# Batch 0's rows of maxima put in place by matmuls and copies, loads put behind later sends, and moves in the last batch and step

## The diff under test

For batch 0 alone, VectorE writes the split maxima into a padded tile, whose first 8 columns of each unit are ones and whose last 16 are zeros (GpSimd fills these), and eight matmuls against the identity put the rows into partitions 96 and up of PSUM; ScalarE copies them from there into q_st in two halves, and no transfer is made. Batch 0's first scores for the exponential go ahead of batch 1's first scores for the maxima, ten warming matmuls go, and the low parts of group 3 come between the maxima of batch 1. SyncE's sends of groups 2 and 3 wait for batch 2's stacks, and the feed-forward loads go behind the stacks of batches 4 and 5. VectorE's wait for group 3's sends moves from batch 1 to batch 2. The last batch gets three warming matmuls. The last batch's power for the layernorm goes behind the first sum of shared units on GpSimd, its layernorm behind unit 3 of step 0. In the last step the leftovers of step 6 are done one to two units earlier, with all of its end inside the step.

```diff
-WARM_FIRST, WARM_SPLITS, WARM_STACK, WARM_ROWS = 7, 3, 6, 10
+WARM_FIRST, WARM_SPLITS, WARM_STACK, WARM_LAST = 7, 3, 6, 3
...
-        mT_first = banks[0:2 * H, 0, 0:S]
+        mT_first = [banks[ROWS_QK:P, n, :] for n in range(2)]
+        m_pad = probs[1][:, 0:TB * U * 32].rearrange("p (t u c) -> p t u c", t=TB, u=U)
...
             stacks_in(2)
+            sp.wait_ge(st_in[2], 16 * (1 + HU))
             group_to_dram(2)
             group_to_dram(3)
-            sp.dma_start(down_w[:, 0:E, :], exp_Wdown.rearrange("e h i -> h e i")).then_inc(fw_in, 16)
...
-            for dst, src in ((rout_b, router_b), (rout_gb, gate_bias), (norm_all, norm_w)):
-                sp.dma_start(dst[:], src.rearrange("(o c) e -> o c e", o=1).broadcast_to((P, C, src.shape[1]))).then_inc(fw_in, 16)
+            def down_weights_in():
+                sp.dma_start(down_w[:, 0:E, :], exp_Wdown.rearrange("e h i -> h e i")).then_inc(fw_in, 16)
...
+            def router_weights_in():
+                sp.dma_start(part_signs[0:BIAS_ROWS, :], signs_c).then_inc(fw_in, 16)
...
             for b in range(B - 1):
                 m_rows_in(sp, b + 1)
                 if b + NST < B:
                     if b + NST in (4, 6):
                         sp.wait_ge(rows_out[(b + NST) // 2], 16 * 3)
                     stacks_in(b + NST)
+                if b == 1:
+                    down_weights_in()
+                if b == 2:
+                    router_weights_in()
...
+            pool.memset(m_pad, 0.0).then_inc(pad_set, 1)
+            pool.wait_ge(pad_set, 1)
+            pool.memset(m_pad[:, :, :, 0:ROWS_MAX - ROWS_QK], 1.0).then_inc(pad_set, 1)
...
             batch(B - 1, 1, False, True)
-            rstd(B - 1)
...
+                if s == 0:
+                    rstd(B - 1)
...
-                    if e == 2 and s:
+                    if e == (0 if s + 1 == len(steps) else 2) and s:
                         rms(s - 1)
-            rstd_end(NG - 2)
+                    if e == 3 and s + 1 == len(steps):
+                        rstd_end(NG - 2)
             for half in range(2):
...
-                if b:
+                if b > 1:
                     for u in range(U):
-                        act.wait_ge(m_in[(b - 1) % NST][u], 16 * ((b - 1) // NST + 1))
-                act.copy(m_rows[:], mT_bank if b else mT_first).then_inc(mT_copied, 1)
+                        act.wait_ge(m_in[(b - 1) % NST][u], rows_sent(b - 1))
+                act.copy(m_rows[:], mT_bank).then_inc(mT_copied, 1)
...
-            copy_m(0)
-            m_rows_in(act, 0)
+            act.wait_ge(mT_done, 1)
+            for half, done in ((0, m_placed), (1, mT_copied)):
+                rows = mT_first[half][0:ROWS_EXP - ROWS_QK, :].rearrange("p (u t) -> p u t", u=2)
+                act.copy(q_st[0][ROWS_QK:ROWS_EXP, 2 * half:2 * half + 2, :], rows).then_inc(done, 1)
...
-                    if u == 3 and s:
+                    if u == (2 if s + 1 == len(steps) else 3) and s:
...
-                hi, lo = (m_split[:].rearrange("p t (u c j) -> p t u c j", c=2, j=HU)[:, :, :, c, :] for c in range(2))
+                if b:
+                    hi, lo = (m_split[:].rearrange("p t (u c j) -> p t u c j", c=2, j=HU)[:, :, :, c, :] for c in range(2))
+                else:
+                    dve.wait_ge(pad_set, 2)
+                    first = ROWS_MAX - ROWS_QK
+                    hi, lo = (m_pad[:, :, :, first + HU * c:first + HU * c + HU].bitcast(F32R) for c in range(2))
...
+                    if b == 0 and k == 2:
+                        qk_low(3)
                     if k == 1 and behind > 1:
+                        if b == 2:
+                            dve.wait_ge(rows_out[3], 16 * 3)
                         layernorm(b - 2)
...
-            qk_low(3)
             batch(0, 0, False)
-            dve.wait_ge(rows_out[3], 16 * 3)
...
-            layernorm(B - 1)
...
+                    if s == 0 and u == 3:
+                        layernorm(B - 1)
...
-                        behind(s - 1, {5: 6, 6: 7}.get(u, u if u < 4 else 4))
+                        behind(s - 1, {1: 2, 2: 3, 3: 6, 4: 7}.get(u, 0))
+                        if u == 5:
+                            end(s - 1)
...
-                if half == 0:
-                    end(len(steps) - 2)
...
-                if b == 1 and k == 0:
-                    pe.wait_ge(mT_copied, 1)
+                if b == 1 and k < 2:
+                    pe.wait_ge((m_placed, mT_copied)[k], 1)
...
-                pe.wait_ge(m_in[p][u], 16 * (b // NST + 1))
+                if b:
+                    pe.wait_ge(m_in[p][u], rows_sent(b))
+                else:
+                    pe.wait_ge((m_placed, mT_copied)[u // 2], 1)
+                if n == 0:
+                    pe.wait_ge(qkl_done, 2 * 3)
...
+                    pe.wait_ge(qkl_done, 2 * NG)
...
+            def transpose_first_m():
+                pe.wait_ge(m_lo, 1)
+                for u in range(U):
+                    for t in range(TB):
+                        at = S * (u % 2) + P * t
+                        last = pe.matmul(mT_first[u // 2][:, at:at + P], m_pad[:, t, u, :], ident[:], start=True, stop=True, skip_group_check=True, tile_position=(0, ROWS_QK))
...
+                if first:
+                    scores_for_exp(b, 0)
                 maxima(0)
                 if last:
                     transposes(0)
@@ -1367,7 +1418,9 @@
                 maxima(1, 2)
                 if not first:
                     transpose_o(b - 1, 1 - p, 0)
-                scores_for_exp(b, 0)
+                    scores_for_exp(b, 0)
+                if last:
+                    keep_warm(WARM_LAST, ident_bf[:], 1)
...
-            transpose_m(0)
-            keep_warm(WARM_ROWS, ident_bf[:], 1)
-            pe.wait_ge(qkl_done, 2 * NG)
```

More of the change, by code:

```diff
@@ L231, in program @@
         mT_copied = sem("mT_copied")
+        m_placed = sem("m_placed")
+        pad_set = sem("pad_set")
         m_in = [[sem(f"m_in{p}{u}") for u in range(U)] for p in range(NST)]
@@ L358, in program, with rows_sent @@
         steps = [(g, rnd) for rnd in range(C) for g in range(NG)]
+        def rows_sent(b):
+            return 16 * (b // NST + (b % NST > 0))
         def m_rows_in(eng, b):
@@ L447, in _ @@
             stacks_in(2)
+            sp.wait_ge(st_in[2], 16 * (1 + HU))
             group_to_dram(2)
             group_to_dram(3)
-            sp.dma_start(down_w[:, 0:E, :], exp_Wdown.rearrange("e h i -> h e i")).then_inc(fw_in, 16)
[L452 to L460, removed]
-            for dst, src in ((rout_b, router_b), (rout_gb, gate_bias), (norm_all, norm_w)):
-                sp.dma_start(dst[:], src.rearrange("(o c) e -> o c e", o=1).broadcast_to((P, C, src.shape[1]))).then_inc(fw_in, 16)
+            def down_weights_in():
+                sp.dma_start(down_w[:, 0:E, :], exp_Wdown.rearrange("e h i -> h e i")).then_inc(fw_in, 16)
+                sp.dma_start(down_w[:, E, :], share_Wdown).then_inc(fw_in, 16)
+                sp.wait_ge(fw_zero, 2)
+                for n in range(2):
+                    sp.dma_start(down_b[3 * E + n:3 * E + n + 1, :], share_bdown.rearrange("(o d) -> o d", o=1)).then_inc(fw_in, 16)
+                for n in range(3):
+                    sp.dma_start(down_b[E * n:E * n + E, :], exp_bdown).then_inc(fw_in, 16)
+            def router_weights_in():
+                sp.dma_start(part_signs[0:BIAS_ROWS, :], signs_c).then_inc(fw_in, 16)
+                sp.dma_start(before[:], before_c).then_inc(fw_in, 16)
+                sp.dma_start(rout_w[:], router_W.rearrange("c h e -> h c e")).then_inc(fw_in, 16)
+                for dst, src in ((rout_b, router_b), (rout_gb, gate_bias), (norm_all, norm_w)):
+                    sp.dma_start(dst[:], src.rearrange("(o c) e -> o c e", o=1).broadcast_to((P, C, src.shape[1]))).then_inc(fw_in, 16)
             for b in range(B - 1):
@@ L1272, in transpose_m @@
                 wait(pe, ot_copied, 4 * b - 2)
-                bank = mT_bank if b else mT_first
                 for t in range(TB):
-                    last = pe.transpose(bank[:, P * t:P * t + P], m_split[:, t, :].bitcast(F32), ident[:])
+                    last = pe.transpose(mT_bank[:, P * t:P * t + P], m_split[:, t, :].bitcast(F32), ident[:])
+                last.then_inc(mT_done, 1)
+            def transpose_first_m():
[4 more added lines that the diff above has]
+                        last = pe.matmul(mT_first[u // 2][:, at:at + P], m_pad[:, t, u, :], ident[:], start=True, stop=True, skip_group_check=True, tile_position=(0, ROWS_QK))
                 last.then_inc(mT_done, 1)
@@ L1434, in _ @@
                     project_v(2 + i // 2, range(2 * (i % 2), 2 * (i % 2) + 2))
-            transpose_m(0)
-            keep_warm(WARM_ROWS, ident_bf[:], 1)
-            pe.wait_ge(qkl_done, 2 * NG)
+            transpose_first_m()
             pe.wait_ge(v_copied, NG)
```

## The computation

```python
def _layernorm(x, axis=-1, eps=1e-05): ...

# x is (8, 256, 128) float32; 16 heads of 8; 6 experts, the best 2 weigh; 2 rounds
def attention(x):
    q, k, v = (x @ Wq + bq), x @ Wk, x @ Wv            # split into heads
    scores = einsum('bhqd,bhkd->bhqk', q, k) / sqrt(8)
    scores = scores - slopes[head] * positions[key]
    attn = softmax(where(causal, scores, -1e9))
    return einsum('bhqk,bhkd->bhqd', attn, v) @ Wo + bo

def ffn(xf):                                            # (2048, 128)
    for j in range(2):
        gate = xf @ router_W[j] + router_b[j]
        weights = softmax of gate over the 2 best of gate + gate_bias[j], 0 elsewhere
        h = einsum('nh,ehi->eni', xf, exp_Wup) + exp_bup
        h = silu(einsum('eni,eij->enj', h, exp_Wg) + exp_bg) * h
        combined = einsum('ne,enh->nh', weights, einsum('eni,eih->enh', h, exp_Wdown) + exp_bdown)
        s = xf @ share_Wup + share_bup                  # 2 shared units
        s = silu(s @ share_Wg + share_bg) * s
        y = xf + combined + (s @ share_Wdown + share_bdown).sum(axis=1)
        xf = y * rsqrt(mean(y * y) + 1e-6) * norm_w[j]
    return xf

x = _layernorm(x + attention(x))
x = _layernorm(x + ffn(x))
```

## Baseline

| what | value |
|---|---|
| time, median of three runs | 335.97 us (335.01 to 336.1) |
| the profiled execution | 336.67 us, its span 334.9 us |
| busy: TensorE, VectorE, GpSimd, ScalarE | 305.8, 229.2, 168.4, 146.9 us |
| chain that ended last | TensorE 62%, issue 11%, VectorE 9%, SyncE's queue 5%, GpSimd 4%, DMA 3%, ScalarE 3% |
| moved by DMA in 46 to 48 and 48 to 50 us | 369 and 261 GB/s |
| granted TensorE clock in 54 to 56, 56 to 58, 58 to 60, 60 to 62, 62 to 64 us | 0.68, 0.50, 0.50, 0.61, 1.00 |
| sends of groups 2 and 3 to memory | 3 of each, 3 MB in all |

### One profiled run, no edit

The page is one execution under the profiler, slowest core; times in us unless marked ns, Lnnn a source line. Parts: engine busy times, 40 slices in busy tenths (PEclk is TensorE's granted clock), DMA queues, the critical chain, the costliest instruction groups (busy, mean ns, idle before and its releaser), DMA issues.

```text
span 334.9 us, 6320 instructions
## 1 busy us (share of the span) xinstructions
PE 305.8 (91%) x2222; PEld 243.0 (73%) x2237; DVE 229.2 (68%) x534; ACT 146.9 (44%) x297; POOL 168.4 (50%) x251
## 2 busy tenths in 40 slices
PE   7999995989999999989979999999999999999860
PEld 3867554757666676767668888889888888878750
DVE  3567753587877878757767368495766859656676
ACT  3633452445654565566532353533445353162400
POOL 4950251755554453574164371754727265483844
PEclk9999997899999999998998999999999999999985
DMA  6767694111203030000605014060401405032102
GB/s 187 219 197 263 212 348 96 30 52 47 79 21 100 5 96 6 3 5 3 182 11 188 0 49 142 3 189 2 157 33 42 150 4 189 0 129 93 33 0 63
DMA packets 27540, 30.38 MB, mean 91 GB/s; under 512 B 3026, under 2 KB 18998, under 8 KB 27510
## 3 DMA queue, kind: packets, MB, share of 16 engines
q1 hardware_dynamic: 27012, 29.75, 28.0%
q10 hardware_dynamic: 498, 0.23, 0.3%
HBM read 22.27 MB, written 7.50 MB: 89 GB/s over the span
## 4 chain that ended last, share of the span: by engine, by line
PE 62%; issue 11%; DVE 9%; SPq 5%; POOL 4%; DMA 3%; ACT 3%; POOLq 0%; ACTq 0%; DVEq 0%
PE banks L1303 19%; PE banks L1350 12%; PE banks L1233 6%; PE banks L1260 4%; PE banks L1242 3%; PE banks L1231 3%; POOL silu_w L599 3%; PE banks L1286 2%; PE banks L1246 2%; PE banks L1204 2%; DVE m_neg L842 2%; DMA qk_rows<-qk_parts 1%; PE banks L1264 1%; DMA w_in<-in_L_attn_Wq_dram 1%; DVE hid_w L1030 1%
## 5 line engine op out<-in xcount | busy, mean ns | idle before, releaser
L1303 PE MATMUL banks<-f_hi,up_gate 128*128 128x512 f32 x256 | 97.4, 420 | 0.5 <-ACT silu L751 0.5
L842 DVE TENSOR_REDUCE m_neg<-banks 128x2 f32<-128x512 f32 (+1 forms) x96 | 64.5, 687 | 32.2 <-PE banks L1233 28.5
L599 POOL TENSOR_TENSOR silu_w<-silu,wb_sb 128x512 f32<-128x512 f32 x48 | 62.9, 1323 | 23.4 <-ACT silu L751 18.4
L657 ACT ACTIVATE probs<-banks 128x1024 f32<-128x1024 f32 x64 | 48.4, 808 | 40.7 <-PE banks L1242 40.7
L751 ACT ACTIVATE silu<-banks,gate_b 128x512 f32<-128x512 f32 x64 | 43.7, 684 | 47.4 <-PE banks L1303 33.9
L1030 DVE SCALAR_TENSOR_TENSOR hid_w<-banks,b_cols,silu_w 128x512 f32<-128x512 f32 x48 | 35.8, 747 | 39.3 <-POOL silu_w L599 34.8
L1350 PEld LDWEIGHTS banks<-down_w,hid_w 128*128 128x128 f32 x384 | 51.6, 196 | 6.9 <-DVE hid_w L1030 2.9
L1303 PEld LDWEIGHTS banks<-f_hi,up_gate 128*128 128x128 f32 x256 | 48.7, 190 | 10.3 <-DVE hid_w L1030 1.4
L1350 PE MATMUL banks<-down_w,hid_w 128*128 128x128 f32 x384 | 52.2, 280 | 2.5 <-DVE hid_w L1030 2.5
L1303 PE MATMUL banks<-f_lo,up_gate 128*128 128x512 f32 x128 | 50.5, 395 | 0.0
L530 POOL TENSOR_TENSOR step<-step 1x1 f32<-1x1 f32 x64 | 11.7, 183 | 75.3 <-ACT probs L657 75.3
(11 more groups left out here) (175 smaller groups left out, 479.0 us busy)
## 6 DMA issues: line engine op xcount, KB each, us to landing
wb_sb<-w_rows SPq DMA_DIRECT2D x48, 256.0 KB, 4.4
q_st<-qk_rows SPq DMA_DIRECT2D x8, 384.0 KB
k_st<-qk_rows SPq DMA_DIRECT2D x32, 96.0 KB
x_sb<-in_L_attn_x_dram SPq DMA_DIRECT2D x4, 256.0 KB, 4.2
qk_rows<-qk_parts SPq DMA_DIRECT2D x2, 512.0 KB, 3.2
qk_rows<-qk_parts SPq DMA_DIRECT2D x1, 1024.0 KB, 4.7
qk_rows<-xb_sb SPq DMA_DIRECT2D x1, 1024.0 KB, 4.7
qk_rows<-x SPq DMA_DIRECT2D x1, 1024.0 KB, 6.4
```

Of the source, the lines that this page charges most:

```text
L599: pool.tensor_tensor(silu_w[e % 2][:], silu[e % 2][:], wb_sb[s % 2][:, e, :], ALU.mult).then_inc(silu_w_done, 1)
L657: act.activation(probs[r][:, lo:lo + w], bank, ACT.Exp).then_inc(exp_done, 1)
L842: dve.tensor_reduce(dst, max_bank[k % 2].rearrange("p (h k) -> p h k", h=heads), AX.X, ALU.max, negate=True).then_inc(max_done, 1)
L1303: last = pe.matmul(bank, w, f[s % NF][:], start=(k == 0), stop=(k == 2))
```

## Measured

Faster: a run takes 2.4% less time than it did.

The changed kernel took 327.27 us (median of four runs, 326.95 to 327.45) against 335.49 for the kernel before in the same runs: ratio 0.9755, 95% interval 0.9729 to 0.9782. One execution of the kernel before differs from the next by more than one of the changed kernel does (beside the experiments it ran from 332.8 to 337.5 us, at mean granted clocks of TensorE of 0.964 to 0.980, the longer executions in the main at the lower clocks). One further execution, 339.1 us at 0.955, counts as slow and is left out.

A forecast was written before the change was run, and what follows sets the result against it. The prediction took the first feed-forward steps and most of attention as bound by TensorE (91% busy), with time only in holes and slow-clock stretches: 2.5 + 2 + 0.5 + 2 + 1.2 = 8.2, from 335.97 to 327.8 us, range 323.5 to 332.0.

The forecast's parts named there:

- The hole in batch 1: Batch 1: moving feed-forward loads later shortens TensorE's 3.10 us idling before the scores for the exponentials; gain 2.5 us.
- The doubt that the rows would queue behind 3 MB of sends: Batch 1: groups 2 and 3 wait for batch 2's stacks, so the rows of maxima may still queue; 2.5 us counted.
- The clock: After batch 1's hole and in 150 to 154: half-clock stretches cost about 4 us together; half comes back, 2 us.
- the strongest way to slower: Batch 1's rows no earlier, both clock drops stay, GpSimd delays its last two products by 2 us: 338 us; slower 0.04.
- Batch 0's placement: Batch 0: matmuls and copies replace a transfer, about 2 us go, mostly into a longer batch 1 wait; gain 0.5 us.
- Step 0: Feed-forward step 0: moving the last batch's layernorm behind a later unit saves 1.2 plus some slow clock: 2 us.
- The last step: Last feed-forward step: earlier moments of the previous group shorten the final products' 2.01 us wait for an operand; gain 1.2 us.

## Afterwards

### Why the prediction was right, and where its terms were not

The time came out as forecast, 327.27 us for 327.8, and the largest cause was the one forecast. That the sum came so near is in part luck, since its errors cancelled: the slow clock was worth more than was put down for it, while the placement in batch 0 cost time instead of saving it and the last step saved a third.

The main cause of the gain is the order of SyncE's transfers. In the kernel before, batch 1's rows of maxima were copied at 47.96 us and issued only at 52.19, behind the feed-forward loads, so TensorE idled 3.1 us and then ran at the 1.2 GHz level, granted clock 0.50, until about 61.5, for 6.7 us. With the loads alone put behind later stacks the kernel took 329.90 us for 335.56, and its first scores of batch 1 started at 51.34 instead of 54.87; with the loads alone put back into the changed kernel the hole returned (3.46 us, scores at 55.70), the clock fell, and the time rose to 333.74. So the loads' place is worth 5.7 us in the kernel before and 6.5 in the changed one.

- *The hole in batch 1, forecast at 2.5 us.* The two traces give 2.7 from first score to first score. The doubt that the rows would queue behind 3 MB of sends did not come true: those sends had been issued by 46.6, and the rows landed within 2.7 us of their issue.
- *The clock, forecast at 2 us with half of the fall kept.* The fall went altogether. From the first scores of batch 1 to batch 0's normalised transposes the traces differ by 2.8 us, and 13 idle-filling matmuls in the hole of the kernel before, which leave batch 1's scores where they were, save the same 2.8 there (the whole kernel gained only 1.5 by them, 334.06 us for 335.56). In the last batch another 0.7 went with a clock fall that showed in the one profile of before; the profile with the loads alone, which has no warming matmuls there, does not show it either, and no more does the profile with the hole filled, so those three matmuls are not shown to be the cause. So the strongest way to slower, the rows landing no earlier and both clock drops staying, did not come about.
- *Batch 0's placement, forecast at 0.5 us of gain, cost 1.2.* This is the step that failed: it was forecast that in batch 0 "eight matmuls and two copies replace it and about 2 us go", "it" being the wait for the transfer, and that most of this turns into a longer wait in batch 1. The first scores for the exponential did come 1.5 us earlier (36.12 for 37.61), but what ends batch 0 is VectorE's chain of reductions for batch 1's maxima. The scores that they read now came behind the first scores for the exponential, and these behind the eight matmuls (to 35.25) and 0.87 us in which TensorE idled for ScalarE's copies; in the kernel before they came at 35.8, behind two transposes and the warming matmuls. So the reductions started at 37.73 instead of 36.47, VectorE idling 3.21 us, and ended 1.1 later. The low parts of group 3 put into that chain filled gaps and cost nothing that shows: from its first reduction to the split it took 10.43 us with them and 10.58 in the kernel before. With batch 0 as it was and all else changed the kernel took 326.08 us, 1.2 less.
- *Step 0, forecast at 2 us.* The traces give 1.2 for the hole, as forecast (low part at 7.69 us behind the last batch's transposes for 8.89), and 1.6 for the clock that fell behind it in the profile of before. The 1.2 is shown by undoing these moves, which brought it back; the 1.6 belongs to the execution that was profiled, since with them undone the wait was 1.54 us again and the clock stayed up. The median with these moves undone, 329.74 us, is 2.5 above the changed kernel; the other 1.3 these runs do not explain (the profiled execution was already 1.2 us later in batch 0).
- *The last step, forecast at 1.2 us, brought 0.3 to 0.4.* With its moves undone the kernel took 327.65 us, with ranges that overlap. The wait of 2.01 us for the last operand did shrink to 0.53, and one of 1.3 us for the sum of step 6 went, but the earlier power (301.48 to 303.28) held up GpSimd's products: the second one started 6.88 us after the shared units (303.28 less 296.40) for 4.95 before (310.34 less 305.39), and TensorE now waited in smaller pieces (0.81 and 0.53 at the end, and 2.1 in three waits of the experts' gate and up products on VectorE, which the profiles without these moves do not show). Its last products start 0.2 us later than without the moves.

Taken one by one, the parts that were undone or done alone come to about 5.7 + 2.5 + 0.4 - 1.2 = 7.4 of the 8.2 us, an estimate from medians of executions that spread by up to 3 us. The sends' wait for batch 2's stacks, VectorE's wait put off to batch 2 and the last batch's three warming matmuls were not undone by themselves, so what each brings stays open.

The Trainium skill's page "TensorE: Matmul & The Clock Gate", Part 1, says that the clock drops to the 1.2 GHz level after TensorE has idled. The traces agree for the hole: 0.50 behind it and 1.00 where it was gone or filled. Behind the same wait of 1.54 us in step 0 the clock fell in two of four profiles, and what decides between them these runs do not show.

### What to carry to other kernels

A small transfer that a stage waits for can be as late as the queue of the engine that issues it (here 4.2 us between copy and issue): look at the time between the copy that makes its source and its issue, and put loads that are needed late behind it, before replacing the transfer itself by work on the engine that bounds the stage. When work is put first, ask which chain ends the stage: earlier first scores were worth nothing, while the later reductions cost 1.2 us. And price an idle stretch of TensorE with the slow stretch that may follow it (here 3.1 us of idling, and 2.8 us lost to the slow clock after it).

### What the runs showed of the hardware

- The clock can fall while TensorE idles or only after its work is back. In the hole of the kernel before, it was granted at 1.00 to 54.5 and at 0.50 from 54.75, just ahead of the scores at 54.87. With the loads back in the changed kernel it was at 0.55 in 54.5 to 55 and 0.50 in 55 to 55.5, before the scores at 55.70. Behind the wait in step 0 of the kernel before it stayed at 1.00 to 174, 1.3 us after the work was back at 172.68, and then fell to 0.50. Behind the hole it rose again only at about 61.5, after 6.7 us in which TensorE was fully busy.
- Two layernorm operations of 128x128 on VectorE, which took 0.60 us at 163.65 in the kernel before, took 2.53 in step 0, both in the kernel before and with step 0's moves undone. There they began at 168.71, just after GpSimd's 128x512 sum at 168.65 (1.28 us), with a 128x512 product on GpSimd right behind it; the second of the two took 1.31 us. The Trainium skill's page "SBUF — State Buffer", section "SBUF: two separate sides", says that VectorE and GpSimd share a pair of ports that one of them holds for a whole instruction. The traces agree: each of the two took about as long as the GpSimd operation beside it, and moved behind unit 3, where only the end of a product lay beside them, they took 0.84 together.
